# Wide scaling and rounding of the features in group 0 of a two-layer graph kernel

### Which function is being tuned?

```python
h = jnp.maximum(_layernorm(x, axis=-1), 0.0)                 # x (4096, 128)
# layer 0: graph attention, W (128, 128), a (256,)
h0 = h @ W.T
e = jax.nn.leaky_relu((h0 @ a1)[:, None] + (h0 @ a2)[None, :], negative_slope=0.2)
att = jax.nn.softmax(jnp.where(adj > 0, e, NEG_INF), axis=1) # adj (4096, 4096), about 0.4% ones
x = x + att @ h0
# layer 1: sum over neighbours
h = jnp.maximum(_layernorm(x, axis=-1), 0.0)
x = x + jax.nn.relu((adj @ h) @ W1 + b1)
```

### What was edited?

A new tile `scaled` (three slots of 512 columns of fp32, on memory that is free by then) holds the product of features and scale. DVE forms it for four tiles in one instruction (`scale_of_f`), ACT rounds it to fp16 in one instruction of 512 columns where it had four of 128, and DVE takes the difference in one instruction of 512 where it had four of 128. In group 0 ACT makes all four tiles of keys of chunks 1 to 7, and DVE none. The wait of `split_pos` on DVE's own keys is adapted.

```diff
--- before.py
+++ after.py
@@ -61,6 +61,8 @@
 ROUNDS = [(g, 0, NB) for g in ORDER[:-1]] + [(ORDER[-1], 0, 2), (ORDER[-1], 2, 1), (ORDER[-1], 3, 1)]
 SC = 4096.0
 EPS = 1e-5
+AHEAD = 3
+SPARED = NCH - 1
 W = F + 1
 XQ = 4
 QB = NJ // XQ
@@ -160,6 +162,7 @@
         work = M[:, (SLOTS - 2) * NJ * IG:(SLOTS - 1) * NJ * IG].bitcast(F32)
         hT = work[:, 0:NT * IG]
         products = work[:, NT * IG:NT * IG + QB * F]
+        scaled = work[:, 0:AHEAD * IG]
 
 
         acc = [ps(f"acc{b}") for b in range(NB)]
@@ -193,7 +196,7 @@
 
         f_made, rsc_made, g_made, f_high, f_cols = sems("f_made rsc_made g_made f_high f_cols")
 
-        xab_high, xab_made = sems("xab_high xab_made")
+        scaled_made, xab_high, xab_made = sems("scaled_made xab_high xab_made")
 
         lone_summed, lone_made = sems("lone_summed lone_made")
 
@@ -406,10 +409,10 @@
 
             def high_of_f(m):
                 c, k = divmod(m, 2)
-                for j in range(c * NB, (c + 1) * NB):
-                    last = a((XA, XB)[k][:, j, 0, 0:F], hc[:, j * F:(j + 1) * F], ACT.Copy,
-                             scale=Gs[:, k * NJ + j:k * NJ + j + 1])
-                last.then_inc(xab_high, 1)
+                o = m % AHEAD * IG
+                act.wait_ge(scaled_made, m + 1)
+                a((XA, XB)[k][:, c * NB:(c + 1) * NB, 0, 0:F],
+                  scaled[:, o:o + IG].rearrange("p (j f) -> p j f", f=F), ACT.Copy).then_inc(xab_high, 1)
 
             act.wait_ge(row_summed, 1)
             a(s_row[:, 0:IG], aux[0][:, :], ACT.Copy).then_inc(row_made, 1)
@@ -423,7 +426,6 @@
             act.wait_ge(f_made, 2)
             for k, X in enumerate((XA, XB)):
                 a(X[:, :, 0, F], Fs[:, k * NJ:(k + 1) * NJ], ACT.Copy, scale=SC).then_inc(f_high, 1)
-            act.wait_ge(g_made, 1)
             high_of_f(0)
             act.wait_ge(si_turned, 2)
             a(s_turned[:, :], aux[0][0:early, 0:P], ACT.Copy).then_inc(s_turned_made, 1)
@@ -432,7 +434,7 @@
                 high_of_f(2 * c + 2)
                 high_of_f(2 * c + 3)
                 keys_free(0, c + 1, c + 1)
-                keys(c + 1)
+                keys(c + 1, CJ)
                 if c < NT - 1:
                     act.wait_ge(row_summed, c + 2)
                     a(s_row[:, (c + 1) * IG:(c + 2) * IG], aux[1 - c][:, :], ACT.Copy).then_inc(row_made, 1)
@@ -567,15 +569,25 @@
                 if end == CJ:
                     last.then_inc(keys_made, 1)
 
+            def scale_of_f(m):
+                c, k = divmod(m, 2)
+                o = m % AHEAD * IG
+                dve.wait_ge(cols_summed, NT)
+                if m >= AHEAD:
+                    dve.wait_ge(xab_made, m - AHEAD + 1)
+                v.tensor_tensor(scaled[:, o:o + IG].rearrange("p (j f) -> p j f", f=F),
+                                hc[:, c * IG:(c + 1) * IG].rearrange("p (j f) -> p j f", f=F),
+                                Gs[:, k * NJ + c * NB:k * NJ + (c + 1) * NB].unsqueeze(2).to_broadcast([P, NB, F]),
+                                ALU.mult).then_inc(scaled_made, 1)
+
             def low_of_f(m):
                 c, k = divmod(m, 2)
+                o = m % AHEAD * IG
                 X = (XA, XB)[k]
                 dve.wait_ge(xab_high, m + 1)
-                for j in range(c * NB, (c + 1) * NB):
-                    last = v.scalar_tensor_tensor(X[:, j, 1, 0:F], hc[:, j * F:(j + 1) * F],
-                                                  Gs[:, k * NJ + j:k * NJ + j + 1], X[:, j, 0, 0:F],
-                                                  ALU.mult, ALU.subtract)
-                last.then_inc(xab_made, 1)
+                v.tensor_tensor(X[:, c * NB:(c + 1) * NB, 1, 0:F],
+                                scaled[:, o:o + IG].rearrange("p (j f) -> p j f", f=F),
+                                X[:, c * NB:(c + 1) * NB, 0, 0:F], ALU.subtract).then_inc(xab_made, 1)
 
             def late_scores(k):
                 for j in range(early + k * LATE, early + (k + 1) * LATE):
@@ -593,7 +605,10 @@
                 dve.wait_ge(act_keys, t + 1)
                 if not (isinstance(t, int) and t < 2):
                     dve.wait_ge(block_summed, (t - 1) * NB)
-                dve.wait_ge(keys_made, t + 1)
+                if not isinstance(t, int) or t >= NCH:
+                    dve.wait_ge(keys_made, t + 1 - SPARED)
+                elif t == 0:
+                    dve.wait_ge(keys_made, 1)
                 v.tensor_tensor(pos[:, o:o + CH].bitcast(U32), m, key[:, o:o + CH].bitcast(U32),
                                 ALU.bitwise_and).then_inc(pos_made, 1)
 
@@ -676,6 +691,9 @@
             dve.wait_ge(f_made, 2)
             v.tensor_tensor(Gs[:, :].rearrange("p (k j) -> p k j", k=2), Fs[:, :].rearrange("p (k j) -> p k j", k=2),
                             rsc[:, :].unsqueeze(1).to_broadcast([P, 2, NJ]), ALU.mult).then_inc(g_made, 1)
+            dve.wait_ge(g_made, 1)
+            scale_of_f(0)
+            scale_of_f(1)
             split_pos(0, 0, 0)
             dve.wait_ge(f_high, 2)
             for k, X in enumerate((XA, XB)):
@@ -683,13 +701,19 @@
                                               ALU.mult, ALU.subtract)
             last.then_inc(f_cols, 1)
             low_of_f(0)
+            scale_of_f(2)
             split_neg(0, 0, 0)
             low_of_f(1)
+            scale_of_f(3)
             for c in range(NCH - 1):
-                keys(0, c + 1, c + 1)
+                last = c == NCH - 2
                 low_of_f(2 * c + 2)
+                if not last:
+                    scale_of_f(2 * c + 4)
                 split_pos(0, c + 1, c + 1)
                 low_of_f(2 * c + 3)
+                if not last:
+                    scale_of_f(2 * c + 5)
                 split_neg(0, c + 1, c + 1)
             dve.wait_ge(row_made, NT)
             keys(1, 0, NCH)
```

### What does the profiler show before the change?

The page is one execution under the profiler, slowest core; times in us unless marked ns, Lnnn a source line. Parts: engine busy times, 40 slices in busy tenths (PEclk is TensorE's granted clock), DMA queues, the critical chain, the costliest instruction groups (busy, mean ns, idle before and its releaser), DMA issues.

```text
span 404.1 us, 9898 instructions
## 1 busy us (share of the span) xinstructions
PE 387.0 (96%) x4006; PEld 317.3 (79%) x4006; DVE 223.5 (55%) x724; ACT 199.7 (49%) x424; POOL 74.5 (18%) x141
## 2 busy tenths in 40 slices
PE   2899999999999999999999999999999999999997
PEld 2788888998998999999999999998544554554586
DVE  5867898996776776776775776675310310110112
ACT  3779997666665665665765765861020000000000
POOL 3953200037050060020131130010062100000000
PEclk9999999999999999999999999999999999999999
DMA  7999999003999959503759757000089994000000
GB/s 234 93 108 107 109 108 106 2 4 108 121 108 107 106 48 106 53 0 27 65 48 95 60 47 74 0 0 0 2 78 106 115 136 62 26 0 28 27 28 28
DMA packets 15128, 27.07 MB, mean 67 GB/s; under 512 B 1920, under 2 KB 2816, under 8 KB 14976
## 3 DMA queue, kind: packets, MB, share of 16 engines
q0 software_dynamic: 11792, 22.30, 54.5%
q1 hardware_dynamic: 3024, 4.39, 3.2%
q10 hardware_dynamic: 288, 0.07, 0.1%
HBM read 87.56 MB, written 2.11 MB: 222 GB/s over the span
## 4 chain that ended last, share of the span: by engine, by line
PE 79%; ACT 12%; DVE 4%; POOL 2%; issue 1%; DMA 1%; DVEq 0%; SPq 0%
PE aux L936 27%; PE acc L858 22%; PE acc L862 12%; PE acc L860 11%; ACT key L378 6%; ACT XAB L410 5%; PE acc L921 2%; PE aux L895 2%; DVE pos L597 1%; DVE neg L604 1%; DMA x<-x_dram 1%; PE aux L774 1%; PE aux L889 1%; POOL rs L264 1%; ACT u L384 1%
## 5 line engine op out<-in xcount | busy, mean ns | idle before, releaser
L858 PE MATMUL acc<-XAB,pos 128*128 128x258 f16 x1008 | 229.6, 273 | 4.0 <-DVE neg L604 4.0
L862 PE MATMUL acc<-XAB,neg 128*128 128x129 f16 x1008 | 224.7, 223 | 0.0
L860 PE MATMUL acc<-XAB,neg 128*128 128x129 f16 x1008 | 221.5, 220 | 0.0
L378 ACT ACTIVATE key<-s_now,bsj 128x512 fp8e4<-128x512 f32 x192 | 122.7, 709 | 23.9 <-DVE neg L604 22.6
L862 PEld LDWEIGHTS acc<-XAB,neg 128*128 128x128 fp8e4 x1008 | 98.4, 98 | 12.5
L858 PEld LDWEIGHTS acc<-XAB,pos 128*128 128x128 fp8e4 x1008 | 100.7, 100 | 6.0 <-issue 3.6
L860 PEld LDWEIGHTS acc<-XAB,neg 128*128 128x128 fp8e4 x1008 | 97.6, 97 | 0.2
L936 PE MATMUL aux<-M,h 128*128 128x512 fp8e4 x384 | 84.2, 379 | 0.0
L597 DVE TENSOR_TENSOR pos<-M,key 128x512 uint32<-128x512 uint32 x64 | 44.3, 692 | 54.4 <-PE acc L862 40.6
L936 PEld LDWEIGHTS aux<-M,h 128*128 128x128 f16 x384 | 37.6, 98 | 43.5
L755 DVE TENSOR_TENSOR tt<-acc,b 128x128 f32<-128x128 f32 x32 | 7.3, 284 | 90.6 <-PE acc L921 90.6
(11 more groups left out here) (100 smaller groups left out, 268.3 us busy)
## 6 DMA issues: line engine op xcount, KB each, us to landing
M<-adj_dram POOLq DMA_DIRECT2D x64, 256.0 KB, 11.0
XAB<-adj_dram POOLq DMA_DIRECT2D x16, 256.0 KB, 19.0
x<-x_dram SPq DMA_DIRECT2D x8, 256.0 KB, 5.0
out_dram<-x SPq DMA_DIRECT2D x7, 256.0 KB, 2.0
s_row<-s_dram POOLq DMA_DIRECT2D x1, 1280.0 KB, 6.9
out_dram<-x SPq DMA_DIRECT2D x1, 128.0 KB, 1.8
out_dram<-x SPq DMA_DIRECT2D x2, 64.0 KB, 1.7
w<-w_dram ACTq DMA_DIRECT2D x1, 64.0 KB, 4.7
```

The lines of the kernel that those rows point to most:

```text
L378: last = a(key[:, o + k * IG:o + (k + 1) * IG].bitcast(F8), s_now[:, :], ACT.Relu, bias=bsj[:, j:j + 1], scale=BIG, saturate=False)
L858: mm(acc[b][:, 0:2 * W], dp, XA[:, j, :, :].rearrange("p k w -> p (k w)"), start=first, stop=end, skip_group_check=True)
L860: mm(acc[b][:, 2 * W:3 * W], dn, XB[:, j, 0, :], start=False, stop=False, skip_group_check=True)
L862: last = mm(acc[b][:, 2 * W:3 * W], dn, XB[:, j, 1, :], start=False, stop=end, skip_group_check=True)
```

### How long did it take before?

| what | value |
|---|---|
| time, median of 3 | 405.6 us |
| profiled execution, time | 406.04 us |
| profiled execution, span | 404.1 us |
| PE busy | 387.0 us, 96% of the span |
| DVE busy | 223.5 us, 55% |
| ACT busy | 199.7 us, 49% |
| POOL busy | 74.5 us, 18% |
| mean granted PE clock | 0.999 of full speed |
| share of the chain that ended last: PE, ACT, DVE | 79%, 12%, 4% |

### Did it help?

Change in run time: +1.4%.

The changed kernel takes 411.28 us (median of 4 runs, 411.22 to 411.8), the kernel before 405.63 us (4 runs, 405.08 to 405.81). The ratio is 1.0142, with a 95% interval of 1.013 to 1.0154: it is slower by 5.7 us. The profiled execution took 411.22 us, with a span of 409.4 us, against 404.1 before. The profiled execution of the kernel before took 406.04 us, 0.4 above its median, so the spans differ by 5.3 us and the medians by 5.65.

What follows compares the result with a forecast made beforehand. A closed loop between DVE and ACT in group 0 was taken to bound the kernel, 5.1 us a chunk against 4.18. A later start and six turns put neg of chunk 7 5.9 us later: 405.6 + 5.9 = 411.5; predicted 411.4, range 409.0 to 413.0.

Steps and rivals of the forecast that it cites:

- ACT sets the pace before: Group 0, old kernel: eight activations, 2.34 us, and three keys, 1.84 us, make 4.18 us a chunk; PE waits each chunk.
- the change wins by busy time alone: Group 0, changed kernel: ACT's and DVE's work each falls to 3.7 us a chunk, which alone would make it faster.
- the loop: Group 0, each chunk: pos, difference, product 3 x 0.61 us, rounding 0.61, four keys 2.45, about 0.2 more: 5.1 against 4.18.
- A wide rounding: ACT, group 0: rounding 512 columns in one instruction should cost the same as a key of 512 columns, 0.61 us.
- the drain of the product and two handoffs: Between DVE and ACT, each chunk of group 0: about 0.2 us of the 5.1 us.
- The start: Two products precede the first pos: pos of chunk 1 at 34.7 instead of 32.98, PE's chunk 1 at 37.3 instead of 35.43.
- The delay reaches the end in full: After neg of chunk 7 the chain is nearly all PE, which takes the 5.9 us to the end.
- The sum: Neg of chunk 7 comes at 66.6 us instead of 60.73, 5.9 us later: 405.6 + 5.9 = 411.5 us.
- the six turns: Group 0, pos of chunk 1 to pos of chunk 7: six times 5.1 us, bringing the latter to 65.4 us.
- The way to the other side: Wide instructions far under 0.61 us, or slack: PE's chunks back to back from 35.4, about 403.4 us; chance of faster 0.07.

### Why was the prediction right?

The forecast was 411.4 us, and 411.28 were measured. The main cause of the slowdown is the place of one instruction in DVE's queue. The names, all in group 0: `pos` and `neg` are DVE's two splits of the adjacency by the keys; a product of features and scale is one `scale_of_f` on DVE, a rounding to fp16 one `high_of_f` on ACT, a difference one `low_of_f` on DVE; a turn is the time from one `pos` to the next. DVE forms the second product of the next chunk behind `pos` of the present one; ACT needs that product before it may start the next keys; and `pos` needs these keys. With that product moved ahead of `pos`, and everything else of the change kept, the kernel took 404.65 us instead of 411.28, a little faster by the median than the kernel before (ratio 0.9984, 0.9971 to 0.9998; three of its ten runs took 406.0 to 406.2 us, at a mean granted clock of 0.996 where the seven others had 1.000).

- *ACT sets the pace before with 4.18 us a chunk, and PE waits at each chunk; with 3.7 us of work a chunk on ACT and DVE the change wins by busy time alone.* Right but for PE's waits. From 50 to 60 us ACT was busy for 9.94 of 10 us before; PE, busy for 9.62 of them, did not wait at each chunk but at four of them between 30 and 66 us, 1.4 us in all. The change cuts ACT's busy time by 5.1 us over the span (199.7 to 194.6), and with the loop open ACT's keys and roundings took 3.49 us a chunk and DVE's six instructions 3.61, which fits into the time that PE needs anyway (PE busy for 10.00 of 10 us).
- *A wide rounding costs as much as a key, 0.61 us.* Nearly: too much by 0.07 us. An isolated rounding runs for 0.63 us by the trace and lets the next instruction start after 0.54 (51.21 to 51.75); the keys run for 0.71 each and start 0.61 apart. The Trainium skill, page "ScalarE: Activation LUTs", section "What ACT_TABLE_LOAD costs", gives 280 ns + 0.833 ns an element with a per-partition bias and 186 ns + 0.833 ns an element with immediate bias and scale, and an overlap of about 93 ns between neighbours. For 512 elements an estimate from that page is 707 and 613 ns; the trace agrees with 709 and 613 to 630 ns.
- *The loop takes 5.1 us a chunk, though no engine is busy for more than 3.7 of it.* Right in the 5.1: 5.10 us from `pos` to `pos`, six times. The trace has `pos`, difference and product to the product's end at 1.90 us, a handoff (end of the one engine's instruction to the start of the other's) at 0.03, the rounding at 0.54, four keys to the end of the last at 2.54, and a handoff at 0.09. The prediction's 0.2 for the drain of the product and two handoffs was given without a row; the trace has 0.07 + 0.03 + 0.09 = 0.19. It had 0.07 too much for the rounding and left out that the last key must run to its end, 0.09 more than its four steps of 0.61; that these two errors cancel is luck. The 3.7 holds for ACT (3.60) and DVE (3.70), but PE was busy for 4.29 us of a turn.
- *The start is later.* Right: from `Gs` to `pos` of chunk 1 it took 7.14 us before and 8.71 after. The prediction had 34.7 - 25.84 = 8.9. ACT may begin the keys of chunk 1 only after it has rounded the fourth product, and DVE's queue, with two products ahead of the first `pos`, ends that product 5.49 us after `Gs`. So these keys start 6.06 us after `Gs` instead of 5.12, and there are four of them. PE began chunk 1 at 36.54 us (35.43 before), where 37.3 was forecast.
- *The delay reaches the end in full.* Right: from `neg` of chunk 7 to the end the span has 343.5 us before and 343.6 after.
- *The sum, 5.9 us.* Measured 5.65 us by the medians and 5.3 by the spans of the profiled runs. Its 405.6 + 5.9 is 411.5, not 411.4, and 34.7 + 6 x 5.1 is 65.3, not 65.4; neither matters. Most of what is missing in the spans is no term of the loop: `Gs` itself came 0.56 us earlier after the change than before, which the prediction held equal. The start was 0.15 us and the six turns together 0.1 us shorter than forecast. The order of the work ahead of `Gs` was not changed. In four kernels with the new shapes `Gs` started at 24.83 to 25.28 us and in two with the old ones at 25.64 and 25.84; why was not tried.
- *The way to the other side* was that the wide instructions take far less than 0.61 us, or that the loop has slack, with 403.4 us for PE's chunks back to back. On DVE the wide ones start 0.60 us apart, a rounding takes 0.54, and the loop has no slack: late in the group ACT waits for 1.50 us of each turn and DVE for 1.40. With the loop open the time was 404.65 us.

The fourth key alone, put on ACT in the kernel before, costs 4.4 us (410.19 us), nearly as much as the whole change. That invites the wrong reading that ACT's added work is the cause. With DVE making that key again and the product still late, ACT has less to do than before the change, and the kernel still took 407.67 us, slower than before (ratio 1.005, 1.0033 to 1.0067), with `pos` every 4.49 us.

That the loop is what costs was also shown from the other side: with `neg` put directly behind `pos`, thus into the loop, and no work added, the kernel took 417.09 us, 5.8 more than the changed kernel (5.9 by the spans), and `pos` came every 5.83 us. About 4.4 of them are the longer turns and about 1.6 are PE at its lower clock after a wait, which had not been foreseen.

### What carries over to other kernels?

Before two engines share a step that each had done alone, write down the queues of both in program order and follow one product around: if it comes back to where it started, add up the whole way, and compare that with the fullest engine. The loop bounds the time even where every engine in it idles (here ACT and DVE were busy for 72% each). It is opened by order alone: put what the other engine needs ahead of the instruction that waits for the other engine; the buffers of this kernel were enough for that as they stood. The Trainium skill, page "Perfetto Trace Analysis", section "Optimization Strategy", says to find the gaps of the engine that one optimizes for and ask how what they wait for can start sooner. The trace agrees, here over three steps: PE's gaps end with `neg`, DVE's gap ahead of `pos` ends with ACT's keys, and ACT's gap of 1.50 us ends with the late product; moving that product gave 6.6 us.

### What did the runs show of the hardware?

- A DVE instruction of 128x512 fp32 or uint32 starts 0.60 us after an independent one, but 0.73 us after the one whose result it waits for (in the kernel with `neg` directly behind `pos`: `pos` at 51.16, `neg` at 51.89).
- Waits of PE can cost twice. In the kernel with `neg` directly behind `pos`, after 2.04 us of waiting ahead of chunk 7, the granted clock fell to its level of 1.2 GHz from about 71.0 to 74.4 us, and three matmuls took 0.43 us instead of 0.23. The length of the wait alone does not decide it: the same 2.04 us ahead of chunk 6 left the clock at 1.00. The Trainium skill, page "TensorE: Matmul & The Clock Gate", section "HAM oscillation — how this bites in real kernels", tells of matmuls that run at the half rate after each wait of about 3 to 5 us for a DMA. The trace shows the same here after a shorter wait, and not after each. The profiled run of the changed kernel has it after a wait of 1.48 us before chunk 1, but there the loss was made up by chunk 3, which waits for `neg` again until 46.74 us. Runs of it with a mean granted clock of 0.983 and of 1.0 took 411.22 and 411.8 us, so the clock is no part of its slowdown.
